# Recurrent layer: the bonus term added by VectorE as it empties the output bank, and squares summed in pairs for two variance matmuls

**Profiler page.** How to read it: one execution, slowest core, us unless ns; L and a number is a source line. 1 busy time by engine, 2 the same in 40 slices (tenths; PEclk the granted TensorE clock), 3 DMA queues, 4 the chain that set the end, 5 groups by cost and what they waited for, 6 DMA issues and landing times. The chain is left out here.

```text
span 3556.9 us, 59841 instructions
## 1 busy us (share of the span) xinstructions
PE 3185.4 (90%) x18432; PEld 2273.4 (64%) x18432; DVE 2339.9 (66%) x4518; ACT 1236.0 (35%) x3438; POOL 1433.8 (40%) x1447
## 2 busy tenths in 40 slices
PE   6899999999999999999985688888888699999999
PEld 4565555555565555555542566666666499999998
DVE  4988989888888888898882455555555443333333
ACT  2232232223223232223222466666666422222221
POOL 2655556554556456555550344444444100000000
PEclk9899999999999999999987899999999799999999
DMA  4000110101000100100002211111110110000000
GB/s 143 11 22 25 31 31 8 31 26 31 15 24 25 32 28 10 29 28 25 16 9 107 84 43 48 36 42 42 48 36 25 63 36 35 35 35 35 35 26 28
DMA packets 95086, 127.73 MB, mean 36 GB/s; under 512 B 21568, under 2 KB 46912, under 8 KB 94880
## 3 DMA queue, kind: packets, MB, share of 16 engines
q1 hardware_dynamic: 94880, 125.21, 11.0%
HBM read 83.22 MB, written 25.17 MB: 30 GB/s over the span
## 5 line engine op out<-in xcount | busy, mean ns | idle before, releaser
L626 POOL TENSOR_TENSOR st<-st,r_ 128x512 f32<-128x512 f32 x512 | 694.6, 1363 | 797.1 <-DVE st L612 797.1
L612 DVE TENSOR_TENSOR_SCAN st<-w_,kv 128x512 f32<-128x512 f32 x512 | 764.3, 1495 | 0.0
L414 PE MATMUL bank<-x,W 128*128 128x256 f32 x2048 | 544.9, 412 | 0.0
L414 PEld LDWEIGHTS bank<-x,W 128*128 128x128 f32 x2048 | 395.5, 203 | 109.7 <-issue 37.1
L1328 POOL TENSOR_SCALAR sc<-sc,rden 128x256 f32<-128x256 f32 x512 | 254.2, 510 | 442.9 <-DVE rden L1301 442.8
L596 DVE TENSOR_TENSOR kv<-bank,k_ 128x510 f32<-128x510 f32 x512 | 343.7, 674 | 108.2 <-PE bank L538 95.1
L1668 DVE CAST glh<-gl 128x256 fp32r<-128x256 f32 x256 | 76.9, 300 | 414.8 <-ACT gl L1658 414.8
L538 PEld LDWEIGHTS bank<-vhl,toall 64*128 64x128 f32 x1024 | 150.6, 191 | 310.5 <-issue 149.0
L1282 DVE CUSTOM_DVE_ANT_0 sc<-bank,mneg 128x256 f32<-128x256 f32 x512 | 195.3, 418 | 203.3 <-PE bank L1239 188.9
L538 PE MATMUL bank<-vhl,toall 64*128 64x256 f32 x1024 | 255.0, 339 | 80.4 <-DVE kv L596 79.9
L1658 ACT ACTIVATE gl<-bank,fcb 128x256 f32<-128x256 f32 x256 | 121.6, 475 | 534.2 <-PE bank L1062 521.2
(11 more groups left out here) (178 smaller groups left out, 6347.9 us busy)
## 6 DMA issues: line engine op xcount, KB each, us to landing
W<-in_w_b SPq DMA_DIRECT2D x12, 1024.0 KB, 9.1
x_t<-in_x SPq DMA_DIRECT2D x16, 512.0 KB, 3.7
vhl<-vhi SPq DMA_DIRECT2D x256, 32.0 KB, 1.8
vhl<-vlo SPq DMA_DIRECT2D x256, 32.0 KB, 1.8
x<-in_x SPq DMA_DIRECT2D x16, 512.0 KB, 3.9
scratch<-xk SPq DMA_DIRECT2D x16, 512.0 KB, 2.9
h_in<-scratch SPq DMA_DIRECT2D x16, 512.0 KB, 3.6
cx<-in_ctxt SPq DMA_DIRECT2D x16, 512.0 KB, 3.8
```

What stands on the lines that cost most here:

```text
L414: last = pe.matmul(bank[:, half * T:(half + 1) * T], W[:, wt, i, c * 128:(c + 1) * 128], x5[:, g, i, :], start=(i == 0), stop=(i == EC - 1))
L612: dve.tensor_tensor_scan(st[:, n % NRING].rearrange("p c t -> p (c t)"), w_[:, par, two, :].rearrange("p c t -> p (c t)"), kv[:, n % NKV]. ...
L626: pool.tensor_tensor(st[:, n % NRING], st[:, n % NRING], r_[:, par, 2 * cp:2 * cp + 2, :], ALU.mult).then_inc(S_POOL.sem, 1)
```

**Timings so far.**

| | us |
|---|---|
| time, median of 3 runs | 3565.33 |
| lowest and highest | 3565.28, 3574.85 |
| the profiled execution's own time | 3558.65 |
| its span in the profile | 3556.9 |
| PE busy | 3185.4 (90%) |
| DVE busy | 2339.9 (66%) |
| ACT busy | 1236.0 (35%) |
| POOL busy | 1433.8 (40%) |

**Reference program.**

```python
def step(s, rkvw):
    r_t, k_t, v_t, w_t = rkvw
    a = k_t[:, :, :, None] * v_t[:, :, None, :]
    out = jnp.einsum('bhk,bhkd->bhd', r_t, u * a + s)     # u * a: the bonus
    return (a + w_t[:, :, :, None] * s, out)
_, outs = jax.lax.scan(step, s0, xs)
att = jnp.moveaxis(outs, 0, 1).reshape(b, l, E)
a4 = att.reshape(b, l, H, S)
m = jnp.mean(a4, axis=-1, keepdims=True)
var = jnp.mean((a4 - m) ** 2, axis=-1, keepdims=True)
att = ((a4 - m) * jax.lax.rsqrt(var + EPS)).reshape(b, l, E) * gn_w + gn_b
x = x + att * g @ Wo.T
```

**Patch.** VectorE, no longer ScalarE, takes a finished chunk out of the bank and adds `zv` in the same instruction; the identity matmul is gone, and the first matmul of a chunk starts the sum in the bank. ScalarE squares `att` from SBUF. VectorE then adds the squares of chunks 2 and 3 to those of 0 and 1 in one instruction at its place for step N, ahead of N_out, and TensorE does two variance matmuls, which wait for it.

```diff
@@ -204,10 +204,11 @@
                                           + (["zv"] if n == ZV_AT else [])])
         S_POOL = steps("S_POOL", [f"rs{n}" for n in range(NE)])
         S_ACT = steps("S_ACT", [f"i{n}" for n in range(NE)])
-        SA_ACT = steps("SA_ACT", [f"{n}{i}" for i in cs for n in ("att", "sq")])
+        SA_DVE = steps("SA_DVE", [f"att{i}" for i in cs])
+        SA_ACT = steps("SA_ACT", [f"sq{i}" for i in cs])
         N_PE = steps("N_PE", ["var"])
         N_ACT = steps("N_ACT", ["sd", "affine"])
-        N_DVE = steps("N_DVE", ["rstd", "norm", "gate"])
+        N_DVE = steps("N_DVE", ["sum", "rstd", "norm", "gate"])
         K_PE = steps("K_PE", ["wo0", "wo1", "turn_a", "turn_b"] + [f"fk{h}" for h in halves]
                      + ["fr0", "fr1", "fv0", "fv1"])
         K_ACT = steps("K_ACT", ["norm", "prev"] + [f"xn{c}" for c in cs] + [f"{n}{h}" for h in halves for n in ("relu", "kk")]
@@ -486,7 +487,7 @@
             dve.wait_ge(P_ACT.sem, P_ACT.count(b, f"r{c}"))
             dve.tensor_tensor(vlo[:, :], VRB[c][:, 0:T], vhi[:, :].bitcast(F32), ALU.subtract).then_inc(P_DVE.sem, 1)
             if later(b):
-                dve.wait_ge(SO_PE.sem, SO_PE.count(b - 1, f"o{2 * c}"))
+                dve.wait_ge(SA_DVE.sem, SA_DVE.count(b - 1, f"att{c}"))
             dve.scalar_tensor_tensor(zv[:, c, :], VRB[c][:, T:2 * T], vcol("bonus", c), k_[:, par, c, :], ALU.mult, ALU.mult)\
                .then_inc(P_DVE.sem, 1)
 
@@ -544,15 +545,15 @@
 
             i, cp, _ = elements[GROUP * g]
             if cp == 0:
-                pe.wait_ge(S_DVE.sem, S_DVE.count(b, "zv"))
                 if i:
-                    pe.wait_ge(SA_ACT.sem, SA_ACT.count(b, f"sq{i - 1}"))
-                pe.matmul(AB[:, 0:T], idn[:, :], zv[:, i, :], start=True, stop=False)
+                    pe.wait_ge(SA_DVE.sem, SA_DVE.count(b, f"att{i - 1}"))
+                else:
+                    pe.wait_ge(S_DVE.sem, S_DVE.count(b, "zv"))
             pe.wait_ge(S_POOL.sem, S_POOL.count(b, f"rs{GROUP * g + GROUP - 1}"))
             for m in range(2):
                 for j in range(GROUP):
                     last = pe.matmul(AB[32 * j:32 * (j + 1), 0:T], tohead[:, 2 * cp + m, 0:32], st[:, (GROUP * g + j) % NRING, m, :],
-                                     start=False, stop=(cp == 1 and m == 1))
+                                     start=(cp == 0 and m == 0), stop=(cp == 1 and m == 1))
             last.then_inc(SO_PE.sem, 1)
 
         def s_pe_begin(pe, b, par):
@@ -564,7 +565,7 @@
                 s_values(pe, b, n + 2)
             if n == RB_AT:
                 if later(b):
-                    pe.wait_ge(SA_ACT.sem, SA_ACT.count(b - 1, f"sq{EC - 1}"))
+                    pe.wait_ge(SA_DVE.sem, SA_DVE.count(b - 1, f"att{EC - 1}"))
                 pe.wait_ge(P_DVE.sem, P_DVE.count(b, f"ru{EC - 1}"))
                 for c in cs:
                     last = pe.matmul(AB[:, T:2 * T], tohead[:, c, :], zv[:, c, :], start=(c == 0), stop=(c == EC - 1))
@@ -617,6 +618,8 @@
                 dve.wait_ge(P_ACT.sem, P_ACT.count(b, f"r{EC - 1}"))
                 dve.tensor_tensor(zv[:, :, :], AB[:, T:2 * T].unsqueeze(1).broadcast_to([128, EC, T]), v_[:, :, :], ALU.mult)\
                    .then_inc(S_DVE.sem, 1)
+            if att_at(n) is not None:
+                s_dve_att(dve, b, att_at(n))
 
         def s_pool(pool, b, par, n):
             cp = elements[n][1]
@@ -637,14 +640,21 @@
             act.activation(kv[:, n % NKV, :, 0], s0t[:, par, 2 * cp:2 * cp + 2, d], ACT.Copy).then_inc(S_ACT.sem, 1)
 
         def s_act_att(act, b, i):
-            act.wait_ge(SO_PE.sem, SO_PE.count(b, f"o{2 * i + 1}"))
+            act.wait_ge(SA_DVE.sem, SA_DVE.count(b, f"att{i}"))
             if i == 0:
-                if later(b):
-                    act.wait_ge(K_PE.sem, K_PE.count(b - 1, "wo1"))
-                    act.wait_ge(N_DVE.sem, N_DVE.count(b - 1, "norm"))
                 act.wait_ge(G_DVE.sem, G_DVE.count(b, "gb"))
-            act.activation(att[:, i, :], AB[:, 0:T], ACT.Copy).then_inc(SA_ACT.sem, 1)
-            act.activation(sq[:, i, :], AB[:, 0:T], ACT.Square).then_inc(SA_ACT.sem, 1)
+            act.activation(sq[:, i, :], att[:, i, :], ACT.Square).then_inc(SA_ACT.sem, 1)
+
+        def s_dve_att(dve, b, i):
+            dve.wait_ge(SO_PE.sem, SO_PE.count(b, f"o{2 * i + 1}"))
+            if i == 0:
+                if later(b):
+                    dve.wait_ge(K_PE.sem, K_PE.count(b - 1, "wo1"))
+                dve.wait_ge(S_DVE.sem, S_DVE.count(b, "zv"))
+            dve.tensor_tensor(att[:, i, :], AB[:, 0:T], zv[:, i, :], ALU.add).then_inc(SA_DVE.sem, 1)
+
+        def s_dve_end(dve, b):
+            s_dve_att(dve, b, EC - 1)
 
         def s_act_begin(act, b, par):
             s_act_first(act, b, par, 0)
@@ -663,14 +673,18 @@
         def n_pe(pe, b):
             if later(b):
                 pe.wait_ge(K_DVE.sem, K_DVE.count(b - 1, "rv1"))
-            pe.wait_ge(SA_ACT.sem, SA_ACT.count(b, f"sq{EC - 1}"))
-            for i in cs:
-                last = pe.matmul(KB[:, 0:T], same[:, :], sq[:, i, :], start=(i == 0), stop=(i == EC - 1))
+            pe.wait_ge(N_DVE.sem, N_DVE.count(b, "sum"))
+            for i in range(2):
+                last = pe.matmul(KB[:, 0:T], same[:, :], sq[:, i, :], start=(i == 0), stop=(i == 1))
             last.then_inc(N_PE.sem, 1)
 
         def n_act(act, b):
             act.wait_ge(N_PE.sem, N_PE.count(b, "var"))
             act.activation(sd, KB[:, 0:T], ACT.Sqrt, bias=small[:, 0:1]).then_inc(N_ACT.sem, 1)
+
+        def n_dve_sum(dve, b):
+            dve.wait_ge(SA_ACT.sem, SA_ACT.count(b, f"sq{EC - 1}"))
+            dve.tensor_tensor(sq[:, 0:2, :], sq[:, 0:2, :], sq[:, 2:4, :], ALU.add).then_inc(N_DVE.sem, 1)
 
         def n_dve(dve, b):
             dve.wait_ge(N_ACT.sem, N_ACT.count(b, "sd"))
@@ -1876,7 +1890,7 @@
             dve.memset(w_[:, :, :, 0], 0.0).then_inc(const_ready, 1)
             dve.wait_ge(const_ready, 5)
             phase_a(dve, {"centre": dve_proj, "weights_in": wait_weights, "s0c": s_dve_centre, "N_gate": n_dve_gate, "X_stat": x_dve1, "X_shift": x_dve_shift, "X_xx": x_dve_xx,
-                          "X_mix": x_dve2, "P_low": p_dve, "G_out": g_dve, "S": s_dve, "N_out": n_dve,
+                          "X_mix": x_dve2, "P_low": p_dve, "G_out": g_dve, "S": s_dve, "S_end": s_dve_end, "N": n_dve_sum, "N_out": n_dve,
                           "wo": k_dve_wo, "k_stat": k_dve_stat, "k_shift": k_dve2, "k_xk": k_dve_xk, "k_xr": k_dve_xr,
                           "fv": k_dve_fv}, LAG)
             end_a(dve)
```

More of the change, by code:

```diff
@@ L639, in s_act_att @@
         def s_act_att(act, b, i):
-            act.wait_ge(SO_PE.sem, SO_PE.count(b, f"o{2 * i + 1}"))
+            act.wait_ge(SA_DVE.sem, SA_DVE.count(b, f"att{i}"))
+            if i == 0:
+                act.wait_ge(G_DVE.sem, G_DVE.count(b, "gb"))
+            act.activation(sq[:, i, :], att[:, i, :], ACT.Square).then_inc(SA_ACT.sem, 1)
+        def s_dve_att(dve, b, i):
+            dve.wait_ge(SO_PE.sem, SO_PE.count(b, f"o{2 * i + 1}"))
             if i == 0:
                 if later(b):
-                    act.wait_ge(K_PE.sem, K_PE.count(b - 1, "wo1"))
-                    act.wait_ge(N_DVE.sem, N_DVE.count(b - 1, "norm"))
-                act.wait_ge(G_DVE.sem, G_DVE.count(b, "gb"))
-            act.activation(att[:, i, :], AB[:, 0:T], ACT.Copy).then_inc(SA_ACT.sem, 1)
-            act.activation(sq[:, i, :], AB[:, 0:T], ACT.Square).then_inc(SA_ACT.sem, 1)
+                    dve.wait_ge(K_PE.sem, K_PE.count(b - 1, "wo1"))
[3 more added lines that the diff above has]
+            s_dve_att(dve, b, EC - 1)
         def s_act_begin(act, b, par):
@@ L967, in build @@
         a_done = [X_PE, X_ACT, X_DVE, X_POOL, P_PE, P_ACT, P_DVE, G_PE, G_ACT, G_DVE, S0_DVE, S_PE, SO_PE, S_DVE, S_POOL,
-                  S_ACT, SA_ACT, N_PE, N_ACT, N_DVE, K_PE, K_ACT, K_DVE, K_POOL]
+                  S_ACT, SA_DVE, SA_ACT, N_PE, N_ACT, N_DVE, K_PE, K_ACT, K_DVE, K_POOL]
         def end_a(eng):
```

**Forecast.** The prediction took TensorE to set the pace in the recurrent layer's sixteen batches, VectorE close behind. Saving less stall gave -4 us, delayed kv products +11: about +7 us, 3572 us, range 3540 to 3598.

**Outcome.** Run time went up by 2.1%.

The changed kernel took 3645.05 us (median of 4 runs, 3641.66 to 3651.25), the kernel before 3569.06 (4 runs, 3565.28 to 3574.85) in the same comparison: a ratio of 1.0213, 95% interval 1.0191 to 1.0236. That is slower by 76 us. The profiled execution of the changed kernel took 3646.64 us, with a span of 3644.8.

A forecast was written before the change was run, and what follows sets the result against it.

The forecast's parts named there:

- the three earlier adds and the late reciprocal: VectorE's bonus adds before the last, and its reciprocal after step N's square root, delay kv products: 0.7 per batch, +11 us.
- 3.64 saved less 3.4 stalled leaves about -0.3 per batch: TensorE, recurrent layer: matmuls removed, less its stand for the sum at the variance matmuls; -4 us in sixteen batches.
- VectorE as the limiter: Recurrent batches: VectorE's 2.26 us work and about 1.5 waiting show nearly whole; 1.5 per batch or more; slower outcome 0.40.
- The fast one: Recurrent batches: both engines absorb the stall in idle time, identity matmuls come off in full; 3545 us; faster outcome 0.22.

The follow-up runs named there:

- bonus part alone: The changed kernel without VectorE's sum, four variance matmuls again waiting for ScalarE's last square, VectorE still adding the bonus: 3595.75 us, ratio 1.0055 against the kernel before.

**Why the prediction was wrong.**

The prediction was 3572 us, range 3540 to 3598, no change; measured were 3645.05 us, ratio 1.0213.

**What comes off and what is added.** The prediction took 3.64 us of matmuls per batch off TensorE and put 2.26 us on VectorE. VectorE's new instructions measured 0.396 and 0.661 us, against 0.413 and 0.61. The removal was sized a little high: with half of the time at 1.2 GHz taken off as lost, TensorE's busy time fell from 104.1 to 100.9 us per batch, an estimate of 3.1 us saved. With the waits taken out of the way, the matmuls' absence shows as a gain of 0.7%.

**The wait at the variance matmuls.** The prediction saw that VectorE's order puts the sum behind the next batch's mixes, a kv product and a scan, and that TensorE, which does the variance matmuls behind it, stands about 3.4 us. Measured: mostly 3.16 or 2.10 us, 2.68 on average (34.8 us in 13 batches). The mechanism was right and the wait somewhat too long: it was read from one batch in which the four mixes began 1.24 us after the last output group and took 2.65 us, where in 11 of 13 batches of that kernel they began after 0.11 us and took 1.67 to 2.39. The bonus add, put at 0.4 us of delay, moved their start to 1.48 to 2.09 us, as it has to wait for that group. It is a main cause: with the sum moved ahead of the mixes, and nothing else changed, the time was 3575.3 us against 3575.35 for the kernel before.

**The other delays.** The prediction put 0.7 us per batch on the three earlier adds and the late reciprocal, through kv products. The sum of idle time came out right, 4.19 us per batch more against 3.4 + 0.7, but in part by luck: the first term was too large, the second too small, and the second wait was another: ScalarE, in order, stands 3.59 us for VectorE's add, its tanh of the decay is late, and TensorE waits 1.66 us for it instead of 0.47. Taking ScalarE's squares one slot later brought the changed kernel to 3598.96 us. That ScalarE's stream now hangs on VectorE's was missing from the prediction, which only said that its copies were not on the path.

**The step that failed: "3.64 saved less 3.4 stalled leaves about -0.3 per batch".** It counts idle time alone and takes the rest of TensorE's work at its old durations. TensorE's busy time did not fall by 3.64 us per batch, it rose by 1.63: its time at 1.2 GHz (instead of 2.4) went from 8.40 to 17.96 us per batch, which is worth 4.8 us of work. The forecast had no term for it. Behind a wait of 3.16 us the granted clock was 0.50 for 6.6 us of work, and eight projection records took 3.78 us instead of 2.00. The sum of the measured terms is 1.63 + 4.19 = 5.82 us per batch, and 13 x 5.82 = 76 of the 88 us between the two profiled executions; the other 12 lie ahead of these batches, in the first two, and nothing was lost behind them. The medians are 76 us apart, because the profiled execution of the kernel before, 3558.65 us, is 10 us below its median.

The same can be read from the time and mean granted clock of every run, by taking off half of the time at 1.2 GHz (span x mean clock, an estimate). What is left is 3393 to 3398 us for the four runs of the changed kernel and 3377 to 3385 for 23 later runs of the kernel before, about 15 us more; the low clock costs about 250 us in the one and 193 in the other at its median, about 57 more. So most of the loss is time at the low clock.

The Trainium skill says in "TensorE: Matmul & The Clock Gate", section "What's actually happening", "the default state is throttled, and activity releases the throttle". The trace agrees in so far as the level fell behind the idle 3.16 us and rose again in the course of the work that followed.

**The main cause** of the 2.1% is therefore that the change put VectorE into two chains of TensorE, late in VectorE's order both times: the sum ahead of the variance matmuls, and the bonus add ahead of ScalarE's squares and so of its tanh. With the sum moved ahead of the mixes and the squares one slot later, so that both waits are gone and every added instruction is kept, the kernel (the mended one below) took 3545.76 us against 3577.12, and TensorE's time at 1.2 GHz fell from 17.96 to 11.29 us per batch. The rival, that VectorE's added work is the cost, is out: VectorE was busy 1299 us of that kernel's 13 batches, and 1304 of the changed kernel's.

**The rivals named beforehand.** VectorE as the limiter, 3590 us, was not what happened. The fast one, 3545 us, named the number of the mended kernel, but not as it came about: the engines did not make the wait up in their idle time, it had to be taken away.

**What stays open.** What decides the total of half-clock time is not settled. It fell with each wait that was taken away (12.60 us with the sum ahead of the mixes, 14.97 with the squares one slot later, 11.29 with both). But with the wait for the sum filled by six matmuls, it left the place behind that wait, came back some 40 us later in the batch, and stood at 17.07 us although idle time was down from 10.39 to 8.14; the kernel took 3646.43 us. The kernel with the bonus part alone had the same idle time and 13.65 us at 1.2 GHz. Idle time by itself does not tell it.

The half-clock time does not stand behind the two waits alone. About half of the increase begins at the variance matmuls (none before, 4.7 us per batch in the changed kernel). The other half begins 46 to 70 us behind the square root of step N (4.7 before, 10.0 now), just behind a wait of 2.25 us for ScalarE that all kernels have, 12 us after the wait for the tanh. With both waits removed it is still 7.9 there. A part of that is the choice of profile: the median run of the mended kernel had a mean granted clock of 0.945 and that of the kernel before 0.946, so at their medians the two lose about the same to the clock, 195 and 193 us.

**What to carry to other kernels.**

When work moves to another engine, find its place in that engine's order and ask what stands ahead of it, and do so for each engine that now waits for it, the third one too: the same five instructions made this kernel 2.1% slower or 0.7% faster by where they and their consumers stood. Price a wait of TensorE above its own length where the profile shows the granted clock falling behind it, but do not expect that filling the wait gives the time back, and look at mean durations of unchanged matmuls after a change: when they rise, compare the granted clock. Two halves of a change can each cost little and together much, when one delays what the other waits for.

**What the runs showed of the hardware.**

- A wait of TensorE of 3.16 us inside a stretch that was otherwise dense was followed by 6.6 us at a granted clock of 0.50. In the changed kernel the four variance records took 2.05 to 2.07 us behind each of the seven waits of 3.08 to 3.23 us, and 1.13 to 1.16 behind the six of 2.09 to 2.17.
- Shorter waits were followed by the low level too. With the sum ahead of the mixes, a wait of 1.68 us was followed by eight records in 3.64 us instead of 1.99; in four of 13 batches the low level began right behind that wait, in nine it did not. In every one of the 13 batches of all eight profiles, a stretch of 3.4 to 10.2 us at 1.2 GHz began 1.7 to 5.1 us after the start of a wait of 2.25 us.
- Matmuls put into the wait kept the clock up behind it (1.03 and 2.00 us where it had been 2.05 and 3.78), but the half-clock time per batch was 17.07 us against 17.96, at another place.
- The kernel before varied by more than one comparison shows: 3565.28 to 3574.85 us in 4 runs, 3549.22 to 3587.76 in 23, and 3560.86 to 3597.29 in 13. It is the clock that varies: the run of 3549.22 us had a mean granted clock of 0.954, the run of 3597.29 us 0.940, and their spans times that clock are 3384 and 3380 us.
